# Row statistics of x made in the tail of the stage before, in a six-stage network on one core

## The chip, the core and the metric

The kernel runs on one core of a Trainium2 chip. The core has five engines with a queue of their own each: TensorE (PE, matrix products; its weight loads are listed as PEld), VectorE (DVE), ScalarE (ACT), GpSimd (POOL) and SyncE (SP, which issues the loads). They wait for one another by semaphores. The metric is the device time of one execution in microseconds.

## What is computed

x is 2 sequences of 1024 tokens with 256 features. Six stages add to it in turn, each on its layer norm:

```python
def _layernorm(x, axis=-1, eps=1e-05):
    m = jnp.mean(x, axis=axis, keepdims=True)
    v = jnp.var(x, axis=axis, keepdims=True)
    return (x - m) / jnp.sqrt(v + eps)
...
x = x + 0.5 * _L0_ffn_ref(_layernorm(x, axis=-1), ...)    # grouped experts, top 8 of 64
x = x + _L0_attn_ref(_layernorm(x, axis=-1), ...)         # causal attention, 16 heads, gated
x = x + 0.5 * _L0_ffn_ref(_layernorm(x, axis=-1), ...)    # grouped experts again
x = x + 0.5 * _L1_ffn_ref(_layernorm(x, axis=-1), ...)    # 7 routed experts and a shared one
x = x + _L1_attn_ref(_layernorm(x, axis=-1), ...)         # Mamba: convolution and state scan
x = x + 0.5 * _L1_ffn_ref(_layernorm(x, axis=-1), ...)    # routed experts again
```

The layer norm of a token needs the mean and the variance of its 256 features, and from them the inverse standard deviation. This case is about when these row statistics are made.

## The kernel before, in words

x stays in SBUF as `all_x`, 16 tiles of 128 tokens; four tiles are a block (`TB` = 4, `NBLK` = 4), so blocks 0 and 1 are the first sequence. Each stage is a function with a program per engine, written out by hand: the order in an engine's queue is the order of the code, and a wait on a semaphore holds all that stands behind it on that engine. Between two stages all engines meet at a barrier. The stages are `grouped_ffn` (names that begin with gffn), `attention` (attn), `grouped_ffn`, `routed_ffn` (rffn), `mamba` and `routed_ffn`.

Row statistics of a block are four `bn_stats` and four `bn_aggr` on VectorE, a square root on ScalarE and a reciprocal on VectorE; the results stand in `RowStats`, which all stages but mamba share. Then VectorE normalises the block (`tensor_scalar`, four instructions), TensorE turns it (`transpose`), ScalarE casts it to the upper part (`xs_hi`, `xT_hi`) and VectorE takes the rest (`xs_lo`, `xT_lo`, by the helper at L103). ScalarE evaluates a function from a table that must be loaded first (`ACT_TABLE_LOAD`); square root, exponential and silu need different ones here, casts need none of their own.

`grouped_ffn` already makes the statistics of x's first three blocks for the stage behind it, between its own products (`row_statistics`, and the reciprocal at L931). So attention and the first `routed_ffn` are called with `known` = 3: `NormAll` then normalises blocks 0 to 2 at once and makes the statistics of block 3 alone. The second `grouped_ffn` (behind attention) and the second `routed_ffn` (behind mamba) have `known` = 0 and make all of them.

In `grouped_ffn` the norm is `NormBlock`. Block 0's statistics and normalising open VectorE's queue; behind them stand the one-hot map, xs_lo, the rest of the gate weights (`cut_rest`), and the router's steps (`router_dve`). ScalarE loads the square root's table, casts small weights, takes the root (L146), loads the exponential's table, casts xs_hi, then the gate and the up weights (`cut`, L814) as their loads land. Block 1's statistics and normalising stand at VectorE's end of that start, ahead of the products of silu and up (L904) and with the spread scalars (L911); block 2's at the end of block 0's experts; block 3's at the end of block 1's. Around each of the three roots ScalarE loads the root's table and then silu's. TensorE's products of the spread scalars of step 1 (L730) wait for L911 of step 0.

In `routed_ffn` the four blocks are normalised first, then the router's logits are turned and VectorE makes the affinities (L1296), on which its top-2 choice and the search for the capacity's threshold rest. TensorE's long stretch of expert products begins around them.

Attention ends with: the last heads cast by ScalarE (L1845) and VectorE (L103), output products in two halves, and two residuals on VectorE (L1951). Mamba ends with four gatings on VectorE (L2654), output products (L2238) and two residuals (L2617).

## Time and profile before

| | us |
|---|---|
| median of 3 runs (2400.08 to 2408.77) | 2400.11 |
| profiled execution | 2391.9 |
| its span, first to last instruction | 2390.2 |

| engine | busy us | share of the span |
|---|---|---|
| TensorE | 2150.7 | 90% |
| VectorE | 1727.9 | 72% |
| ScalarE | 1124.4 | 47% |
| GpSimd | 1162.1 | 49% |

Mean granted clock of TensorE: 0.963 of 2.4 GHz. A share of busy time is a mean over six stages with different limits; what a change in one place is worth is read from the engines' timelines there. A timeline row gives the start, the duration, the engine, the line, the operation with its tiles, the count, and in brackets how long the engine sat idle before it and what ended that.

### The profile page before, as it was taken

Reading aid. Unit: us, or ns where it says so; the run is one execution under the profiler, and the core shown is the slowest. Engines: PE = TensorE matmul, PEld = TensorE weight load, DVE = VectorE, ACT = ScalarE, POOL = GpSimd, SP = SyncE. Lnnn points to the kernel's source line nnn. Section 1 sums busy time; section 2 is a strip of 40 time slices with the busy share of each in tenths; the row PEclk is TensorE's granted clock in tenths of the full one; section 3 lists DMA queues with packets and bytes.
Section 4 is the critical chain, followed back from the end, with each engine's and each line's share of the span. In section 5 each row is a group of like instructions: output and inputs, shape, how many; then the busy total and the mean of one; then the engine's idle time right before and its main releaser. Section 6 shows DMA issues by size and latency. Waiting matters only on the chain. (4 is left out here: it accounts for less than half of the span.)

```text
span 2390.2 us, 35525 instructions
## 1 busy us (share of the span) xinstructions
PE 2150.7 (90%) x11868; PEld 1643.6 (69%) x11868; DVE 1727.9 (72%) x3396; ACT 1124.4 (47%) x2208; POOL 1162.1 (49%) x1035
## 2 busy tenths in 40 slices
PE   6999879999999999999969999898897989877798
PEld 5778768888888888888857778687333334323587
DVE  6454467777776767776755553777899999998776
ACT  5333255555555555565534332432575546543431
POOL 2222365666565656665422222341277777766242
PEclk9999999999999999999989999999899989999899
DMA  3000100000000000000020000101011101010101
GB/s 111 1 1 1 46 18 1 4 12 10 1 7 10 10 1 1 1 1 2 1 76 1 1 1 1 36 21 30 23 38 33 37 28 39 32 36 22 36 21 36
DMA packets 35512, 46.94 MB, mean 20 GB/s; under 512 B 6833, under 2 KB 24497, under 8 KB 35330
## 3 DMA queue, kind: packets, MB, share of 16 engines
q1 hardware_dynamic: 35330, 44.65, 5.8%
q8 instruction: 98, 1.61, 0.3%
q14 instruction: 84, 0.69, 0.1%
HBM read 42.41 MB, written 2.23 MB: 19 GB/s over the span
## 5 line engine op out<-in xcount | busy, mean ns | idle before, releaser
L2198 POOL TENSOR_TENSOR mamba_state_times_C<-mamba_state,mamba_C_on_all 128x512 f32<-128x512 f32 x256 | 335.5, 1334 | 139.1 <-DVE mamba_state L2646 104.1
L1610 POOL TENSOR_SCALAR attn_prob<-attn_prob,attn_inv_row_sum,attn_step_gate 128x256 f32<-128x256 f32 (+7 forms) x256 | 210.5, 823 | 253.4 <-DVE attn_inv_row_sum L1932 251.2
L103 POOL TENSOR_TENSOR gffn_hiddenT_lo<-gffn_gate_up,gffn_hiddenT_hi 128x512 fp32r<-128x512 f32 x88 | 114.2, 1298 | 399.5 <-ACT gffn_hiddenT_hi L820 398.9
L1838 ACT CAST attn_probT_hi<-banks 128x512 fp32r<-128x512 f32 (+3 forms) x384 | 172.2, 484 | 234.9 <-PE banks L1727 234.9
L2266 PE MATMUL banks<-mamba_state_times_C,all_ident 128*128 128x512 f32 x512 | 263.2, 629 | 11.7 <-POOL mamba_state_times_C L2198 10.7
L2485 ACT ACTIVATE banks<-mamba_delta,mamba_A 128x512 f32<-128x512 f32 x244 | 168.1, 690 | 188.5 <-DVE mamba_state L2646 187.4
L103 DVE TENSOR_TENSOR attn_probT_lo<-banks,attn_probT_hi 128x512 fp32r<-128x512 f32 (+3 forms) x384 | 200.0, 548 | 59.0 <-ACT attn_probT_hi L1838 57.3
L1925 DVE TENSOR_REDUCE attn_row_max<-banks 128x1 f32<-128x256 f32 (+7 forms) x256 | 192.0, 750 | 65.7 <-PE banks L1718 62.8
L1830 ACT ACTIVATE attn_prob<-banks,attn_minus_max 128x256 f32<-128x256 f32 (+7 forms) x256 | 192.3, 751 | 39.2 <-DVE attn_minus_max L1927 38.6
L107 PE MATMUL banks<-attn_probT_hi,attn_v_hi 128*128 128x256 f32 (+1 forms) x640 | 184.6, 288 | 15.5 <-DVE attn_probT_lo L103 15.5
L2266 PEld LDWEIGHTS banks<-mamba_state_times_C,all_ident 128*128 128x128 f32 x512 | 97.9, 199 | 145.0 <-issue 91.3
L1727 PE MATMUL banks<-all_ident,attn_prob 128*128 128x128 f32 x1152 | 173.1, 278 | 17.8 <-DVE attn_probT_lo L103 17.8
L108 PE MATMUL banks<-attn_probT_lo,attn_v_hi 128*128 128x256 f32 (+1 forms) x640 | 180.8, 282 | 0.0
L109 PE MATMUL banks<-attn_probT_hi,attn_v_lo 128*128 128x256 f32 (+1 forms) x640 | 180.3, 282 | 0.0
L828 ACT ACTIVATE gffn_silu_gate<-banks 128x512 f32<-128x512 f32 x88 | 52.4, 597 | 254.9 <-PE banks L755 254.7
L1727 PEld LDWEIGHTS banks<-all_ident,attn_prob 128*128 128x128 f32 x1152 | 129.2, 142 | 33.5 <-issue 14.3
L2646 DVE TENSOR_TENSOR_SCAN mamba_state<-banks,mamba_last_state,mamba_state_input 128x512 f32<-128x512 f32 x122 | 148.0, 1261 | 2.9 <-ACT banks L2485 2.6
L904 DVE TENSOR_TENSOR gffn_gate_up<-gffn_silu_gate,banks 128x512 f32<-128x512 f32 x88 | 60.2, 684 | 123.9 <-ACT gffn_silu_gate L828 123.9
L2646 DVE TENSOR_TENSOR_SCAN mamba_state<-banks,mamba_state_input 128x512 f32<-128x512 f32 x122 | 141.3, 1202 | 7.0 <-ACT banks L2485 6.9
L2633 DVE TENSOR_TENSOR mamba_state_input<-mamba_delta_x,banks 128x2048 f32<-128x2048 f32 x64 | 144.5, 2258 | 0.1
L107 PEld LDWEIGHTS banks<-attn_probT_hi,attn_v_hi 128*128 128x128 f32 x640 | 122.8, 192 | 21.7 <-DVE attn_probT_lo L103 14.6
L108 PEld LDWEIGHTS banks<-attn_probT_lo,attn_v_hi 128*128 128x128 f32 x640 | 122.8, 192 | 0.0
(403 smaller groups left out, 6486.9 us busy)
## 6 DMA issues: line engine op xcount, KB each, us to landing
mamba_C_on_all<-mamba_C_rows SPq DMA_DIRECT2D x64, 256.0 KB, 3.1
rffn_w<-in_f_w SPq DMA_DIRECT2D x16, 256.0 KB, 2.8
gffn_raw_w<-in_f_gate_proj_w SPq DMA_DIRECT2D x2, 1408.0 KB, 6.5
gffn_raw_w<-in_f_up_proj_w SPq DMA_DIRECT2D x2, 1408.0 KB, 9.4
gffn_raw_w<-in_f_down_proj_w SPq DMA_DIRECT2D x2, 1408.0 KB, 7.2
all_x<-in_x SPq DMA_DIRECT2D x4, 512.0 KB, 11.1
attn_wq<-in_at_wq SPq DMA_DIRECT2D x4, 512.0 KB, 3.9
attn_wo<-in_at_wo SPq DMA_DIRECT2D x4, 512.0 KB, 4.0
```

What stands on the lines that cost most here:

```text
L103: return eng.tensor_tensor(lo, value, hi.bitcast(F32), ALU.subtract)
L107: pe.matmul(out, lhs[0], rhs[0], start=start, stop=False)
L108: pe.matmul(out, lhs[0], rhs[1], start=False, stop=False)
L109: return pe.matmul(out, lhs[1], rhs[0], start=False, stop=stop)
L1610: pl.tensor_scalar(pr, pr, rden[:, n:n + 1], step_gate[:, b, i, h:h + 1], ALU.mult, ALU.mult).then_inc(s_sp, 1)
L1727: ins = pe.transpose(turn[part % 2][:, j * P:(j + 1) * P], prob[:, n % PB, (lo + j) * P:(lo + j + 1) * P], consts["ident"][:, :])
L1830: act.activation(prob[:, n % PB, 0:(i + 1) * P], score[n % 2][:, 0:(i + 1) * P], ACT.Exp, bias=ntop[:, n:n + 1], scale=SCALE, accum_out=de ...
L1838: act.copy(pT.hi[:, lo:lo + width, i % TB * P:(i % TB + 1) * P], turn[part % 2][:, 0:width * P].rearrange("p (j q) -> p j q", j=width)).th ...
L1925: dve.tensor_reduce(top[:, n:n + 1], score[n % 2][:, 0:(i + 1) * P], AX.X, ALU.max).then_inc(s_mx, 1)
L2198: pl.tensor_tensor(hc[:, g % HCR, :], h[:, g % HR, :], call[:, g // C % CB, :], ALU.mult).then_inc(s_hc, 1)
L2266: pe.matmul(bankY[c][:, :], consts["ident"][:, :], hc[:, g % HCR, :], start=False, stop=True, skip_group_check=True).then_inc(s_y, 1)
L2646: dve.tensor_tensor_scan(h[:, g % HR, :], decay_bank(g)[:, :], inp[:, step % 2, c, :], first, ALU.mult, ALU.add).then_inc(s_h, 1)
```

## The change

Attention and mamba now make the statistics of x's first three blocks in their own tails, by a new class `LeftStats`, and every stage but those behind a `routed_ffn` is told so by `known` = 3 (the first stage has 0). `NormBlock` learns to skip what is known. On ScalarE the second `grouped_ffn` opens with the exponential's table and no second load, and its roots for blocks 0 to 2 are gone.

```diff
+class LeftStats:
+    def block(self, dve, n):
         r = self.rows
         for g in range(n * TB, n * TB + TB):
             ins = dve.bn_stats(r.bn[:, g, :], self.x[:, g, :])
...
+    def act_std(self, act):
+        r = self.rows
+        act.wait_ge(self.s_var, NBLK - 1)
+        act.activation(r.std[:, r.first], r.mv[:, r.first, 1], ACT.Sqrt, bias=self.eps[:, 0:1]).then_inc(self.s_std, 1)
...
+    def inverse(self, dve):
+        r = self.rows
+        dve.wait_ge(self.s_std, 1)
+        dve.reciprocal(r.rstd[:, r.first], r.std[:, r.first]).then_inc(self.s_rstd, 1)
...
# NormBlock.dve_stats, act_std
+        if n < self.known:
+            return
...
# NormBlock.dve_apply
+        if n >= self.known:
+            dve.wait_ge(self.s_std, n - self.known + 1)
+            dve.reciprocal(r.rstd[:, at], r.std[:, at]).then_inc(self.s_rstd, 1)
+            dve.wait_ge(self.s_rstd, n - self.known + 1)
...
# grouped_ffn, ScalarE
-                act.preload_act_table_set("sqrt_and_others")
+                act.preload_act_table_set("exp_and_others" if known else "sqrt_and_others")
...
-                act.preload_act_table_set("exp_and_others")
+                if not known:
+                    act.preload_act_table_set("exp_and_others")
...
# attention, ScalarE's tail; the same two lines end mamba's ScalarE program
                     head_hi(g, UNITS - 1)
+                    act.preload_act_table_set("sqrt_and_others")
+                    left.act_std(act)
...
# attention, VectorE's tail
                         prob_lo(g, n)
+                    dve.wait_ge(s_xa, g * 4 + 2)
+                    left.block(dve, 0)
+                    left.block(dve, 1)
                     head_lo(g, UNITS - 1)
+                    left.block(dve, 2)
                     residual(g, b, 2)
+                    left.inverse(dve)
                     residual(g, b, 3)
...
# mamba, VectorE's tail
-                for i in range(2):
-                    add_out(CHS - 1, i, psum[i])
+                dve.wait_ge(s_xa, (CHS - 1) * 2)
+                left_stats.block(dve, 0)
+                left_stats.block(dve, 1)
+                add_out(CHS - 1, 0, psum[0])
+                left_stats.block(dve, 2)
+                left_stats.inverse(dve)
+                add_out(CHS - 1, 1, psum[1])
...
# program
-            known = NBLK - 1 if s and stages[s - 1] == "F0" else 0
+            known = NBLK - 1 if s and stages[s - 1] != "F1" else 0
```

VectorE's queue where mamba ends and the last stage begins, before; `mamba_y_gated` are the gatings, `all_x` the residuals, and the branches the stage's end:

```order
2120 L2654 TENSOR_TENSOR mamba_y_gated<-banks,mamba_silu_z 128x512 x4
2121 L2617 TENSOR_TENSOR all_x<-all_x,banks 128x512 x2
2122 L2130 UNCONDITIONAL_BRANCH
2123 L1277 UNCONDITIONAL_BRANCH
2124 L207 BN_STATS all_row_bn_stats<-all_x 128x6 x4
2125 L212 BN_AGGR all_row_mean_var<-all_row_bn_stats 128x2 x4
2126 L224 RECIPROCAL all_row_rstd<-all_row_std 128x4
2127 L230 TENSOR_SCALAR rffn_silu_and_hidden<-all_x,all_row_mean_var,all_row_rstd 128x256 x4
2128 L207 BN_STATS all_row_bn_stats<-all_x 128x6 x4
2129 L212 BN_AGGR all_row_mean_var<-all_row_bn_stats 128x2 x4
2130 L103 TENSOR_TENSOR rffn_xT_lo<-banks,rffn_xT_hi 128x2x512
```

The same place in the changed kernel, from behind the gatings on:

```order
2120 L206 BN_STATS all_row_bn_stats<-all_x 128x6 x4
2121 L211 BN_AGGR all_row_mean_var<-all_row_bn_stats 128x2 x4
2122 L206 BN_STATS all_row_bn_stats<-all_x 128x6 x4
2123 L211 BN_AGGR all_row_mean_var<-all_row_bn_stats 128x2 x4
2124 L2667 TENSOR_TENSOR all_x<-all_x,banks 128x512
2125 L206 BN_STATS all_row_bn_stats<-all_x 128x6 x4
2126 L211 BN_AGGR all_row_mean_var<-all_row_bn_stats 128x2 x4
2127 L222 RECIPROCAL all_row_rstd<-all_row_std 128x12
2128 L2667 TENSOR_TENSOR all_x<-all_x,banks 128x512
2129 L2178 UNCONDITIONAL_BRANCH
2130 L1316 UNCONDITIONAL_BRANCH
2131 L268 TENSOR_SCALAR rffn_silu_and_hidden<-all_x,all_row_mean_var,all_row_rstd 128x256 x8
```

Three blocks of statistics moved from behind the branches to both sides of the first residual, and the last stage opens with eight normalising instructions.

ScalarE's queue in the start of the second `grouped_ffn`, before, from the softT cast on:

```order
1068 L628 CAST gffn_softT<-banks 128x512
1069 L146 ACT_TABLE_LOAD
1070 L146 ACTIVATE all_row_std<-all_row_mean_var,all_eps 128x4
1071 L828 ACT_TABLE_LOAD
1072 L828 ACTIVATE gffn_silu_gate<-banks 128x512 x2
```

And in the changed kernel:

```order
1068 L666 CAST gffn_softT<-banks 128x512
1069 L866 ACT_TABLE_LOAD
1070 L866 ACTIVATE gffn_silu_gate<-banks 128x512 x2
1071 L858 CAST gffn_hiddenT_hi<-gffn_gate_up 128x512
```

One table load and the root are gone from between the softT cast and silu. On VectorE the bn_stats, bn_aggr and reciprocal of block 1 are gone from the same place.

## Rows read from the trace of the kernel before

**Rows 1.** The page, its first part: busy time, share and instructions of each engine.

```profile
PE 2150.7 (90%) x11868; PEld 1643.6 (69%) x11868; DVE 1727.9 (72%) x3396; ACT 1124.4 (47%) x2208; POOL 1162.1 (49%) x1035
```

**Rows 2.** Timeline of VectorE in the last stage's start: us, duration, instruction, idle before.

```profile
2210.10 1.46 DVE L207 BATCH_NORM_STATS2 all_row_bn_stats<-all_x 128x6 f32<-128x256 f32 x4 [0.90 <-PEq L65]
...
2240.20 0.27 DVE L1296 TENSOR_TENSOR rffn_affinity<-banks,rffn_expert_bias 128x112 f32<-128x112 f32 x1 [3.70 <-PE banks L334]
```

**Rows 3.** Timeline of VectorE in the first routed stage's start, statistics known.

```profile
1499.11 2.67 DVE L230 TENSOR_SCALAR rffn_silu_and_hidden<-all_x,all_row_mean_var,all_row_rstd 128x256 f32<-128x256 f32 x8 [0.91 <-PEq L65]
...
1519.83 0.28 DVE L1296 TENSOR_TENSOR rffn_affinity<-banks,rffn_expert_bias 128x112 f32<-128x112 f32 x1 [3.71 <-PE banks L334]
```

**Rows 4.** Stretches behind both starts: us, each engine's busy time, clock, DMA.

```profile
1519.80:1662.00 142.20, 135.69 (x776) 116.64 (x776) 112.93 (x358) 44.38 (x79) 54.15 (x47) 1.00 0.05 15
...
2240.20:2382.30 142.10, 135.64 (x776) 116.60 (x776) 112.93 (x358) 44.30 (x78) 54.09 (x46) 1.00 0.05 15
```

**Rows 5.** Timeline of VectorE in the second grouped stage's start.

```profile
1214.64 1.40 DVE L135 BATCH_NORM_STATS2 all_row_bn_stats<-all_x 128x6 f32<-128x256 f32 x4 [0.89 <-PEq L65]
1216.19 0.38 DVE L140 BATCH_NORM_AGGREGATE all_row_mean_var<-all_row_bn_stats 128x2 f32<-128x6 f32 x4
...
1218.68 1.62 DVE L157 TENSOR_SCALAR gffn_xn<-all_x,all_row_mean_var,all_row_rstd 128x256 f32<-128x256 f32 x4
...
1225.85 3.38 DVE L103 TENSOR_TENSOR gffn_gate_w_lo<-gffn_raw_w,gffn_gate_w_hi 128x2816 fp32r<-128x2816 f32 x1 [1.21 <-ACT gffn_gate_w_hi L814]
...
1230.93 0.42 DVE L533 TENSOR_REDUCE gffn_row_stat<-gffn_router_probs 128x4 f32<-128x256 f32 x1 [0.90 <-ACT gffn_router_probs L617]
```

**Rows 6.** Timeline of VectorE in the scan's tail.

```profile
2200.55 0.69 DVE L2654 TENSOR_TENSOR mamba_y_gated<-banks,mamba_silu_z 128x512 f32<-128x512 f32 x1 [0.17 <-PE banks L2266]
...
2205.06 0.69 DVE L2617 TENSOR_TENSOR all_x<-all_x,banks 128x512 f32<-128x512 f32 x1 [3.81 <-PE banks L2238]
...
2208.51 0.69 DVE L2617 TENSOR_TENSOR all_x<-all_x,banks 128x512 f32<-128x512 f32 x1 [2.76 <-PE banks L2238]
```

**Rows 7.** Timeline of ScalarE where the last stage begins.

```profile
2210.06 1.28 ACT L1171 ACT_TABLE_LOAD   x1 [13.98 <-PEq L65]
```

**Rows 8.** Timeline of VectorE in attention's tail.

```profile
1205.18 0.69 DVE L103 TENSOR_TENSOR attn_headsT_lo<-banks,attn_headsT_hi 128x512 fp32r<-128x512 f32 x1 [5.32 <-ACT attn_headsT_hi L1845]
...
1209.16 0.69 DVE L1951 TENSOR_TENSOR all_x<-all_x,banks 128x512 f32<-128x512 f32 x1 [3.29 <-PE banks L109]
```

**Rows 9.** Weight loads of the second grouped stage: SyncE's timeline; us to landing.

```profile
1216.16 0.47 SPq L447 DMA_DIRECT2D gffn_raw_w<-in_f_gate_proj_w  x1
...
gffn_raw_w<-in_f_gate_proj_w SPq DMA_DIRECT2D x1, 1408.0 KB, 6.4
gffn_raw_w<-in_f_up_proj_w SPq DMA_DIRECT2D x1, 1408.0 KB, 9.3
```

**Rows 10.** Timeline of ScalarE there, casts of the gate and up weights.

```profile
1223.28 2.54 ACT L814 CAST gffn_gate_w_hi<-gffn_raw_w 128x2816 fp32r<-128x2816 f32 x1
...
1228.04 2.54 ACT L814 CAST gffn_up_w_hi<-gffn_raw_w 128x2816 fp32r<-128x2816 f32 x1
```

**Rows 11.** Timeline of VectorE at block 1 of that stage.

```profile
1245.44 1.38 DVE L135 BATCH_NORM_STATS2 all_row_bn_stats<-all_x 128x6 f32<-128x256 f32 x4
...
1250.96 0.68 DVE L911 TENSOR_TENSOR gffn_gate_up<-gffn_gate_up,banks 128x512 f32<-128x512 f32 x1
```

**Rows 12.** Timeline of ScalarE at block 1.

```profile
1247.71 1.28 ACT L828 ACT_TABLE_LOAD   x1
...
1249.00 1.08 ACT L828 ACTIVATE gffn_silu_gate<-banks 128x512 f32<-128x512 f32 x2
```

**Rows 13.** Timeline of TensorE at block 1.

```profile
1246.19 0.40 PE L755 MATMUL banks<-gffn_softT,gffn_gate_of_mask 128*128 128x512 f32 x1
...
1251.69 0.39 PE L730 MATMUL banks<-gffn_scalar_partsT,gffn_group_to_rows 128*128 128x512 bf16 x1 [3.74 <-DVE gffn_gate_up L911]
```

**Rows 14.** The stretch behind that wait: busy times, granted clock after POOL's.

```profile
1251.70:1255.20 3.50, 3.50 (x21) 3.48 (x22) 1.65 (x3) 1.60 (x2) 1.27 (x1) 0.55 0.00 0
```

More of the change, by code:

```diff
@@ L112, with __init__ @@
 class NormBlock:
-    def __init__(self, pool, x, psum, consts, rows, loaded=None):
-        self.x, self.psum, self.c, self.rows, self.loaded = x, psum, consts, rows, loaded
+    def __init__(self, pool, x, psum, consts, rows, known, loaded=None):
+        self.x, self.psum, self.c, self.rows, self.known, self.loaded = x, psum, consts, rows, known, loaded
         self.xn = pool.sb("xn", [P, TB, D])
@@ L184, in __init__ @@
         self.std, self.rstd = pool.sb("row_std", [P, NT]), pool.sb("row_rstd", [P, NT])
+        self.first = slice(0, NT - TB)
+class LeftStats:
+    def __init__(self, pool, x, rows, eps):
+        self.x, self.rows, self.eps = x, rows, eps
+        self.s_bn, self.s_var = pool.sem("left_bn_stats"), pool.sem("left_var_ready")
+        self.s_std, self.s_rstd = pool.sem("left_std_ready"), pool.sem("left_rstd_ready")
+        self.mark = pool.sem("left_mark")
+    def block(self, dve, n):
+        r = self.rows
+        for g in range(n * TB, n * TB + TB):
+            ins = dve.bn_stats(r.bn[:, g, :], self.x[:, g, :])
+        ins.then_inc(self.s_bn, 1)
+        dve.wait_ge(self.s_bn, n + 1)
+        alone(dve, self.mark)
+        for g in range(n * TB, n * TB + TB):
+            ins = dve.bn_aggr(r.mv[:, g, :], r.bn[:, g, :])
+        ins.then_inc(self.s_var, 1)
+    def act_std(self, act):
[3 more added lines that the diff above has]
+    def inverse(self, dve):
+        r = self.rows
+        dve.wait_ge(self.s_std, 1)
+        dve.reciprocal(r.rstd[:, r.first], r.std[:, r.first]).then_inc(self.s_rstd, 1)
 class NormAll:
@@ L342, in load_tokens, with grouped_ffn @@
                  x_dram[rows, :].rearrange("(t p) d -> p t d", p=P)).then_inc(loaded[n], 16)
-def grouped_ffn(nc, stage, x, psum, consts, w, rows, x_dram=None, loaded=None):
+def grouped_ffn(nc, stage, x, psum, consts, w, rows, known, x_dram=None, loaded=None):
     G, GS, I = 8, 8, 176
@@ L356, in grouped_ffn @@
         s_lp, s_lt, s_lg = pool.sem("logitsT_products"), pool.sem("logitT_ready"), pool.sem("logits_turned")
-        norm = NormBlock(pool, x, psum.pair(0), consts, rows, loaded)
+        norm = NormBlock(pool, x, psum.pair(0), consts, rows, known, loaded)
         xs = norm.xs
@@ L1424, in attention @@
         norm = NormAll(pool, x, psum, consts, prob, xT, rows, known)
+        left = LeftStats(pool, x, rows, consts["eps"])
         raw_gate, wgate = pool.sb("gate_w", [P, KD, 2 * H]), Split(pool, "gate_w", [P, KD, 2 * H])
@@ L2079, in mamba @@
         s_ys, s_op, s_xa = pool.sem("y_gated"), pool.sem("out_products"), pool.sem("residual_added")
+        left_stats = LeftStats(pool, x, rows, consts["eps"])
         bankBC, bankX, bankA, bankY = psum[0], psum[1], psum[2:4], psum[4:8]
@@ L2570, in _ @@
                         take_z(k, which, bankX)
+                act.preload_act_table_set("sqrt_and_others")
+                left_stats.act_std(act)
             @block.vector
@@ L2801, in program @@
         for s, stage in enumerate(stages):
-            known = NBLK - 1 if s and stages[s - 1] == "F0" else 0
+            known = NBLK - 1 if s and stages[s - 1] != "F1" else 0
             if stage == "F0":
-                grouped_ffn(nc, f"gffn{s}", x, psum, consts, w0, rows, a["x"], None if s else loaded)
+                grouped_ffn(nc, f"gffn{s}", x, psum, consts, w0, rows, known, a["x"], None if s else loaded)
             elif stage == "A":
@@ L2807, in program @@
             elif stage == "M":
-                mamba(nc, f"mamba{s}", x, psum, consts, wm)
+                mamba(nc, f"mamba{s}", x, psum, consts, wm, rows)
             elif stage == "F1":
```

11 lines of the change are left out of this document (5 added, 6 removed).

## The prediction, made before the changed kernel ran

> **What bounds the kernel now.** The page's busy shares come first: TensorE is busy for 90% of the span, VectorE for 72% [rows 1], so over the long stretches only TensorE's work could shorten the kernel, and this change removes none of it. It touches the places where TensorE has nothing to do yet: the starts of stages. So I read, for the two starts that change, each engine's timeline, and for every wait what ended it. The last stage (routed experts, behind the scan) opens with bn_stats at 2210.10 us, and its router's affinities, the first step that all later work of the router hangs on, come at 2240.20 [rows 2]: 30.10 us, in which statistics, the square root on ScalarE, normalising, turning and casting follow one another for four blocks. The same stage at its first use already has the statistics of three blocks; it opens with eight normalising instructions at 1499.11 and reaches the affinities at 1519.83 [rows 3], 20.72 us. From there to the end the two are alike: 142.20 and 142.10 us, TensorE busy for 135.69 and 135.64, clock 1.00 in both [rows 4]. The third place is the grouped experts behind attention: bn_stats at 1214.64, first normalising at 1218.68 [rows 5].
>
> **Base.** The sum is made against the profiled execution, 2391.9 us (span 2390.2 us, with 1.7 us around it). The median of the runs shown, 2400.11 us, lies 8.2 us above it; a saving is taken off either unchanged.
>
> **Part 1, the last stage.** Its start becomes the start that the trace holds at 1499.11, instruction for instruction on VectorE (the order of the changed kernel shows it). Saved: 30.10 - 20.72 = 9.38 us. The gate weights' load is issued at the stage's start in both cases and is inside both numbers. Bounds: 9.0 and 9.8, as the clock at the start may fall a little differently. What is behind it is alike [rows 4], so nothing is late next.
>
> **Part 2, the scan's tail, which pays for part 1.** Added on VectorE: three blocks of 4 bn_stats and 4 bn_aggr, and a reciprocal. A block takes from 1214.64 to 1216.19 + 0.38 = 1216.57, so 1.93 us, of which some 0.07 overlaps with the next instruction [rows 5]. Two blocks (3.8 us) go behind the last gating, which ends at 2200.55 + 0.69 = 2201.24; the residual behind them waits for TensorE's output products until 2205.06 anyway, 3.81 us of idle time [rows 6]. Cost 0, with no slack to speak of; up to 0.3 if the bn_stats take the 1.46 us that some do. Queued behind these two blocks is the residual of the first two tiles, and nobody waits for that but block 2 and the stage's end. Block 2 runs from 2205.7 to 2207.6; then ScalarE's square root (the round trip there and back is 0.4 us, an estimate) and the reciprocal 0.18 end at 2208.2, and the last residual could not start before 2208.51 [rows 6]. ScalarE is idle for 13.98 us before 2210.06 [rows 7], so its table load lies there. If these covers were gone, the price would be 3 blocks, 5.8 us. I take 0, range 0 to 0.4.
>
> **Part 3, attention's tail.** Two blocks (3.8 us) stand ahead of the last cast of the heads, which waits 5.32 us for ScalarE; block 2 (1.9 us) ahead of a residual that waits 3.29 us [rows 8]. Both are covered with 1.4 us to spare, and the reciprocal with it. TensorE waits for the cast (output products) and would be late only if the two blocks outlasted the 5.32. ScalarE is idle there, and its table load and square root cost nothing. Cost 0.
>
> **Part 4, the grouped experts' start.** Removed: 4 bn_stats, 4 bn_aggr, the wait for the square root, the reciprocal. Normalising moves from 1218.68 to the stage's start, 4.04 us earlier [rows 5]. Little of it survives, since the weights take its place. The gate weights' load is issued at 1216.16 and lands 6.4 us later, at 1222.56 [rows 9]; ScalarE now casts them at 1223.28 [rows 10], so the cast can move by 0.72 us and no more, and VectorE's rest of the gate weights (1225.85, behind that cast [rows 5]) with it. Then VectorE's router step is 0.7 us earlier. The exponential behind it had to wait for ScalarE's cast of the up weights, which runs from 1228.04 to 1230.58 [rows 10]; these weights, issued about 0.5 us behind the gate's, land 9.3 us after that, at 1226.0 [rows 9], so that cast now ends at 1228.5 and the exponential starts when VectorE's step ends, 1229.4. The row behind it, at 1230.93 with 0.90 us of idle time [rows 5], moves to 1229.87. From there VectorE is the chain up to 1245, nearly without idle time: 1.06 us earlier. Bounds: 0 (TensorE waits longer ahead of the mask products, may run them at 1.2 GHz, and hands the picked experts over later) and 1.3.
>
> **Part 5, block 1 in the same stage.** At 1245.44 VectorE did bn_stats, bn_aggr, waited, took the reciprocal and normalised; meanwhile ScalarE loaded the square root's table, then from 1247.71 silu's (1.28 us), and silu started at 1249.00 [rows 11, 12]. Without them silu's table is loaded right behind the softT cast, long before TensorE's gate products are there; these started at 1246.19 and lasted 0.40 [rows 13], so they end at 1245.5 with the 1.06. Silu 0.60, product 0.7, VectorE's softT copy 0.7, and the product L911, which ran at 1250.96, runs at about 1247.4. TensorE waited 3.74 us for it and went on at 1251.69 [rows 13]; it goes on at 1248.1. So 3.57 us in all, of which 1.06 was counted: 2.5 us more. Bounds 1.8 and 2.9.
>
> On the table loads the Trainium skill speaks against me. The page ScalarE: Activation LUTs, section What ACT_TABLE_LOAD costs, gives 1.28 us for the load and about 1.38 us of drain beside it, 2.66 us for every switch. By that, silu's table would be ready only near 1246.3, and part 5 would be worth 1.6 instead of 2.5. The trace's row has silu start 1.29 us after its load began, so I go by the row.
>
> **Part 6, the clock behind that wait.** From 1251.7 to 1255.2 the granted clock is 0.55, that is mostly 1.2 GHz; TensorE had been waiting 3.74 us just before, and it is busy for all of the 3.50 us [rows 13, 14]. With the wait down to 1.2 us I expect it to stay at 2.4 GHz: the same work then takes 3.50 x 0.55 = 1.93, at most 1.57 less. Some of that is lost in fixed casts between; I take 1.4, bounds 0 and 1.57.
>
> Blocks 2 and 3 of this stage: TensorE runs the down products meanwhile, so block 2's removed statistics save nothing; block 3 is unchanged.
>
> **Sum.** 9.38 + 0 + 0 + 1.06 + 2.5 + 1.4 = 14.3 us. Profiled execution 2391.9 - 14.3 = 2377.6; against the median 2400.1 - 14.3 = 2385.8 us, a ratio of 0.994. A measurement of this kernel can tell about 0.5% (12.0 us) from no change, and the forecast lies just beyond it.
>
> **Rivals.**
> 1. The stage behind attention gives only part 5, since the weights' loads and the low clock take the rest: 9.4 + 2.5 = 11.9 us, 2388.2. For it: the landing at 1222.56 already eats 3.3 of 4.04 us. Against: both clock and loads would have to fall badly.
> 2. The scan's tail does not hide its blocks: VectorE's two blocks outlast 3.81 us, or the reciprocal waits for ScalarE and holds the last residual. One or two blocks of 1.9 show: 14.3 - 3.8 = 10.5, 2389.6. For it: no slack in the first gap, 0.3 us in the second. Against: the blocks' durations are those of rows.
> 3. Slower: TensorE enters the last stage's long stretch from a shorter start and its clock does not come back. Work done at 1.2 instead of 2.4 GHz takes twice as long, so it decides when 14.3 us worth of full-speed work, 28.6 us of time, is done at 1.2 GHz; with 60 us of such time the kernel takes 2400.1 - 14.3 + 30 = 2415.8. Against it: the start that is copied leads into 142.20 us at clock 1.00 [rows 4].
> 4. The change does not do what it says (statistics made twice, or still waited for): 2400. The order shows that the instructions are gone from the stages' starts.
>
> **How the numbers follow.** Forecast (12.7 to 15.5 us saved) 0.56; rival 1, 0.20; rival 2, 0.12; more than 15.5, 0.07; rival 3, 0.03; rival 4, 0.02. The runs before spread from 2391.9 to 2408.8, so a median can land some us off even where the sum holds; the range takes that in, 2377 to 2395. Faster by over 0.5% needs 12.0 us: most of the forecast's share (0.47), all of the 0.07, a third of rival 1 and little of rival 2, together 0.62; slower by over 0.5%, 0.03; the rest, 0.35.
>
> **What would show it.** Part 1: affinities 20.7 us after the last stage's first VectorE instruction. Part 2: the scan's two residuals still 3.4 us apart, and 3.8 us behind the last gating. Part 4: gate cast right at the load's landing, about 8 us behind the stage's start (8.7 before). Part 5: TensorE's wait for L911 near 1.2 us instead of 3.74. Part 6: clock near 1.0 behind it. The prediction is wrong if either tail grows by over 1 us, or if the first start is not 9 us shorter.

## The result, and the profile after

| | before | changed |
|---|---|---|
| median, in the same comparison (6 runs each) | 2400.84 us (2397.31 to 2410.39) | 2383.57 us (2380.11 to 2387.37) |
| ratio, 95% interval | | 0.9924 [0.9901, 0.9948] |
| profiled execution | 2391.9 us, span 2390.2 | 2382.28 us, span 2380.6 |

The changed kernel is faster by 17.3 us by the medians (12.5 to 23.8 by the interval); the two profiled executions differ by 9.6 us only. The page's first part, which answers to [rows 1], hardly moved: TensorE is busy for 5.8 us less, VectorE for 2.9 us more.

```profile
PE 2144.9 (90%) x11838; PEld 1642.3 (69%) x11868; DVE 1730.8 (73%) x3392; ACT 1122.0 (47%) x2202; POOL 1165.3 (49%) x1035
```

So the difference is read stage by stage. SyncE issues a stage's first load when the stage begins; these rows of its timeline (us, duration, line, tile) are the starts of the last four stages and the end. First the kernel before, then the changed one.

```profile
1214.59 0.38 SPq L444 DMA_DIRECT2D gffn_router_w<-in_f_gate_w  x1
...
1499.06 0.37 SPq L1109 DMA_DIRECT2D rffn_gate_w<-in_f_gate_w  x1
...
1662.01 0.38 SPq L2133 DMA_DIRECT2D mamba_conv_w<-in_mb_conv_w  x1
...
2210.06 0.38 SPq L1109 DMA_DIRECT2D rffn_gate_w<-in_f_gate_w  x1
...
2382.26 0.39 SPq L2815 DMA_DIRECT2D out_x<-all_x  x1
```

```profile
1214.71 0.38 SPq L482 DMA_DIRECT2D gffn_router_w<-in_f_gate_w  x1
...
1495.57 0.37 SPq L1148 DMA_DIRECT2D rffn_gate_w<-in_f_gate_w  x1
...
1659.13 0.38 SPq L2181 DMA_DIRECT2D mamba_conv_w<-in_mb_conv_w  x1
...
2209.90 0.38 SPq L1148 DMA_DIRECT2D rffn_gate_w<-in_f_gate_w  x1
...
2372.65 0.40 SPq L2870 DMA_DIRECT2D out_x<-all_x  x1
```

Differences of neighbouring rows are the stages' lengths. Between the two executions: up to attention's end +0.12, grouped experts 284.47 to 280.86 (-3.61), first routed experts +0.61, scan 548.05 to 550.77 (+2.72), last routed experts 172.20 to 162.75 (-9.45). The sum is -9.61. The stages that the change touches lost 13.06 us, and the scan, whose code differs only in its tail, took some of it back. The experiments below say whether that is the change's doing.

**The last stage** (VectorE's timeline) answers to [rows 2] and now reads like [rows 3]:

```profile
2209.95 2.35 DVE L268 TENSOR_SCALAR rffn_silu_and_hidden<-all_x,all_row_mean_var,all_row_rstd 128x256 f32<-128x256 f32 x7 [0.94 <-PEq L65]
...
2230.53 0.28 DVE L1335 TENSOR_TENSOR rffn_affinity<-banks,rffn_expert_bias 128x112 f32<-128x112 f32 x1 [3.70 <-PE banks L372]
```

20.58 us from the first instruction to the affinities, instead of 30.10.

**The scan's tail** (VectorE, then ScalarE) answers to [rows 6]:

```profile
2200.36 0.69 DVE L2704 TENSOR_TENSOR mamba_y_gated<-banks,mamba_silu_z 128x512 f32<-128x512 f32 x1 [0.17 <-PE banks L2314]
2200.96 1.39 DVE L206 BATCH_NORM_STATS2 all_row_bn_stats<-all_x 128x6 f32<-128x256 f32 x4
...
2204.32 0.38 DVE L211 BATCH_NORM_AGGREGATE all_row_mean_var<-all_row_bn_stats 128x2 f32<-128x6 f32 x4
2204.86 0.69 DVE L2667 TENSOR_TENSOR all_x<-all_x,banks 128x512 f32<-128x512 f32 x1 [0.17 <-PE banks L2286]
...
2207.76 0.23 DVE L222 RECIPROCAL all_row_rstd<-all_row_std 128x12 f32<-128x12 f32 x1 [0.37 <-ACT all_row_std L217]
2208.31 0.69 DVE L2667 TENSOR_TENSOR all_x<-all_x,banks 128x512 f32<-128x512 f32 x1 [0.32 <-PE banks L2286]
```

```profile
2207.42 0.31 ACT L217 ACTIVATE all_row_std<-all_row_mean_var,all_eps 128x12 f32<-128x12 f32 x1 [10.39 <-DVE all_row_mean_var L211]
```

The idle 3.81 us before the first residual are 0.17 now, the 2.76 before the second 0.32 and 0.37. Both residuals still wait for TensorE, 4.50 us behind the last gating (4.51 before) and 3.45 us apart (3.45 before). Attention's tail, which answers to [rows 8], has the same picture with more slack: 1.55 and 1.43 us of idle time are left.

```profile
1205.27 0.69 DVE L103 TENSOR_TENSOR attn_headsT_lo<-banks,attn_headsT_hi 128x512 fp32r<-128x512 f32 x1 [1.55 <-ACT attn_headsT_hi L1885]
...
1209.24 0.69 DVE L1993 TENSOR_TENSOR all_x<-all_x,banks 128x512 f32<-128x512 f32 x1 [1.43 <-PE banks L109]
```

**The grouped experts' start** did not go as forecast. VectorE's timeline, which answers to [rows 5] and [rows 11]:

```profile
1214.76 3.16 DVE L162 TENSOR_SCALAR gffn_xn<-all_x,all_row_mean_var,all_row_rstd 128x256 f32<-128x256 f32 x4 [0.91 <-PEq L65]
...
1225.42 3.51 DVE L103 TENSOR_TENSOR gffn_gate_w_lo<-gffn_raw_w,gffn_gate_w_hi 128x2816 fp32r<-128x2816 f32 x1 [3.17 <-ACT gffn_gate_w_hi L852]
...
1230.20 0.42 DVE L571 TENSOR_REDUCE gffn_row_stat<-gffn_router_probs 128x4 f32<-128x256 f32 x1 [0.48 <-ACT gffn_router_probs L655]
...
1238.88 0.42 DVE L593 TENSOR_SCALAR gffn_flat<-banks 128x256 f32<-128x256 f32 x1 [1.25 <-PE banks L698]
...
1249.34 0.69 DVE L943 TENSOR_TENSOR gffn_gate_up<-gffn_silu_gate,banks 128x512 f32<-128x512 f32 x1 [1.91 <-ACT gffn_silu_gate L866]
```

The four normalising instructions take 3.16 us instead of 1.62. L571 is 0.85 us earlier in the stage than before, but then VectorE waits 1.25 us for the picked experts (L593), where it had no idle time at all before. TensorE's timeline says why: it waits 2.38 us for the gate weights' rest where it waited 0.65 before, and what comes behind runs slowly.

```profile
1228.98 0.41 PE L107 MATMUL banks<-gffn_gate_w_hi,gffn_mask_windows_hi 128*64 128x176 f32 x1 [2.38 <-DVE gffn_gate_w_lo L103]
...
1251.40 0.39 PE L768 MATMUL banks<-gffn_scalar_partsT,gffn_group_to_rows 128*128 128x512 bf16 x1 [1.33 <-DVE gffn_gate_up L950]
```

The same 8 us of the stage, 12 to 20 us behind its start (the clock is the number behind POOL's), before and changed:

```profile
1226.59:1234.59 8.00, 6.53 (x45) 4.74 (x44) 6.64 (x20) 4.12 (x5) 0.00 (x0) 0.90 0.00 0
```

```profile
1226.71:1234.71 8.00, 5.73 (x29) 5.30 (x30) 7.03 (x22) 3.43 (x4) 0.00 (x0) 0.50 0.00 0
```

Clock 0.50 is 1.2 GHz all the way: 29 matmuls in the stretch instead of 45. And 29 to 35 us behind the start, where silu waits for TensorE (the 1.91 us at L943), the clock is down again, at 0.72:

```profile
1243.71:1249.71 6.00, 5.34 (x22) 3.92 (x23) 3.93 (x13) 2.47 (x3) 0.00 (x0) 0.72 0.01 2
```

### The profile page after: what moved, and what is told of

Read it like the earlier page. It is cut to its first block and busy times, and to the rows that moved or that the text cites. A ratio compares the mean times of both kernels' runs of the same rounds, so it can differ in the third digit from the quotient of the medians.

```text
span 2380.6 us, 35482 instructions
## 1 busy us (share of the span) xinstructions
PE 2144.9 (90%) x11838; PEld 1642.3 (69%) x11868; DVE 1730.8 (73%) x3392; ACT 1122.0 (47%) x2202; POOL 1165.3 (49%) x1035
## 3 DMA queue, kind: packets, MB, share of 16 engines
q8 instruction: 98, 1.61, 0.3%
## 5 line engine op out<-in xcount | busy, mean ns | idle before, releaser
L107 PE MATMUL banks<-attn_probT_hi,attn_v_hi 128*128 128x256 f32 (+1 forms) x640 | 184.6, 288 | 15.5 <-DVE attn_probT_lo L103 15.5
L1767 PEld LDWEIGHTS banks<-all_ident,attn_prob 128*128 128x128 f32 x1152 | 129.4, 143 | 33.5 <-issue 14.4
L943 DVE TENSOR_TENSOR gffn_gate_up<-gffn_silu_gate,banks 128x512 f32<-128x512 f32 x88 | 60.3, 685 | 123.4 <-ACT gffn_silu_gate L866 123.4
```

Source lines behind the costliest of these rows:

```text
L107: pe.matmul(out, lhs[0], rhs[0], start=start, stop=False)
L1767: ins = pe.transpose(turn[part % 2][:, j * P:(j + 1) * P], prob[:, n % PB, (lo + j) * P:(lo + j + 1) * P], consts["ident"][:, :])
```

## The experiments

Times are medians; the ratio is against the kernel before on the same chip. Each group of four kernels (1 and 2, 3 to 6, 7 and 8 with pool_again) ran on one chip. Stage lengths are from each kernel's own profiled execution, differences of SyncE's rows as above; "grouped" is the grouped experts' stage behind attention.

| run | median us | ratio [95%] | grouped | scan | last |
|---|---|---|---|---|---|
| before, first look | 2400.84 | | 284.47 | 548.05 | 172.20 |
| before_again | 2397.06 | 1.000 [0.999, 1.0011] | 284.44 | 550.97 | 173.33 |
| tails_only | 2394.30 | 0.9991 [0.9971, 1.0011] | 284.40 | 546.49 | 172.71 |
| scan_only | 2393.22 | 0.9965 [0.9947, 0.9983] | 284.28 | 550.87 | 162.71 |
| attn_only | 2395.50 | 0.9986 [0.9969, 1.0003] | 280.60 | 551.03 | 172.79 |
| block0_only | 2388.62 | 0.9961 [0.9944, 0.9977] | 285.07 | 551.00 | 162.76 |
| changed, first look | 2383.57 | 0.9924 [0.9901, 0.9948] | 280.86 | 550.77 | 162.75 |
| after_again | 2385.48 | 0.9945 [0.9927, 0.9964] | 278.00 | 546.46 | 162.76 |
| after_third | 2380.63 | 0.9933 [0.9906, 0.9959] | 280.79 | 550.90 | 162.74 |
| pe_kept_busy | 2384.82 | 0.9958 [0.9941, 0.9974] | 281.13 | 551.17 | 162.70 |
| pool_behind_xn | 2381.27 | 0.9925 [0.9911, 0.9939] | 277.74 | 550.98 | 162.72 |
| pool_again | 2382.55 | 0.9938 [0.9917, 0.9959] | 280.48 | 546.51 | 162.74 |
| gate_by_act | 2390.66 | 0.9965 [0.9949, 0.9982] | 283.52 | 551.07 | 162.72 |
| pool_and_act | 2388.66 | 0.9956 [0.9939, 0.9973] | 286.83 | 546.58 | 162.73 |

**1. before_again and after_again: which stage lengths repeat.** Both unchanged.

> The kernel before, once more, unchanged. It gives a second look at the stages' lengths, which the comparison of two single executions needs: the two profiled executions shown so far differ by 9.6 us, the medians by 17.3 us. Theory: stage for stage the lengths repeat within 0.5 us (grouped experts behind attention 284.5 us, first routed experts 163.0, last routed experts 172.2), and only the scan varies, by some us (548.1 in the first look), with the clock at its start. Rival: the lengths of all stages vary alike, in proportion. Median expected 2400, ratio to itself 1.000 within 0.002.

> The changed kernel, once more, unchanged. The first look had 280.9 us for the grouped experts behind attention, 163.6 and 162.8 for the routed experts, 550.8 for the scan. Theory: all but the scan repeat within 0.5 us; the 2.7 us by which the scan was longer than in the kernel before are its own spread (the clock at its start was 0.69 in one stretch instead of 0.83) and come out differently here. Rival: the changed kernel makes the scan longer by 2.7 us each time, and this comes back. Ratio 0.992 to 0.995.

Measured: the scan is 551 or 546.5 us long, whatever the kernel, and was 548.05 once. The difference lies at its start, and in the granted clock there: the stretch from its first load to its second row of C took 144.5 us in the first look of before, 147.1 in before_again and 142.9 in after_again, and behind it the lengths agree to 0.5 us. The clock 16 to 32 us behind the scan's start, before_again and then after_again:

```profile
1678.03:1694.03 16.00, 13.59 (x25) 4.70 (x24) 11.36 (x24) 9.65 (x15) 0.00 (x0) 0.83 0.00 0
```

```profile
1681.67:1697.67 16.00, 12.96 (x27) 4.14 (x26) 12.82 (x26) 11.40 (x18) 0.43 (x1) 0.90 0.00 1
```

So the +2.72 us of the first comparison are no effect of the change. The theory missed in two places: the grouped experts took 278.00 us once, not within 0.5 us of 280.86, and the last stage of the kernel before 173.33 instead of 172.20. Over all 14 executions the first stage, whose code is the same in all of them, varied too (283.4 to 288.1 us), and attention with the added tail (926.9 to 933.2). A single execution can't be compared with another to better than some 10 us. Its stages can be compared, each to within the spread that its own code shows.

**2. scan_only and attn_only: the two halves.** The edit of the first; the second is its mirror image, with the scan's tail as before.

```
-            known = NBLK - 1 if s and stages[s - 1] != "F1" else 0
+            known = NBLK - 1 if s and stages[s - 1] in ("F0", "M") else 0
...
-                    dve.wait_ge(s_xa, g * 4 + 2)
-                    left.block(dve, 0)
-                    left.block(dve, 1)
                     head_lo(g, UNITS - 1)
-                    left.block(dve, 2)
                     residual(g, b, 2)
-                    left.inverse(dve)
...
```

> Half of the change: only the scan leaves the statistics of three blocks, to the last routed experts; attention and the grouped experts behind it are as before. By the sum of the prediction (parts 1 and 2) this half is worth 9.4 us: the last stage 162.8 us long instead of 172.2, grouped experts 284.5 as before, time about 2391, ratio 0.996. Rival: the last stage's gain is given back before the end, then under 5 us.

> The other half: only attention leaves the statistics, to the grouped experts; the scan and the last stage are as before. By the prediction's parts 4 to 6 this half is worth 4.96 us; by the first trace of the changed kernel 3.6 us (280.9 instead of 284.5 us for the grouped experts). Time about 2396, ratio 0.998. Rival: the stage starts of the two halves hang together (clock) and the half is worth nothing alone.

Measured: 2397.28 x 0.0035 = 8.4 us for the scan's half, 2397.28 x 0.0014 = 3.4 us for attention's, together 11.8 us, beside 13.2 us for the whole change in the same comparison. The intervals are wide (4.1 to 12.7 us for the scan's half, and attention's includes 1.000), so the stage lengths carry the reading: 162.71 us for the last stage and 280.60 for the grouped experts, each within 0.3 us of the changed kernel's first look and each without the other half. The last stage's gain stays to the end, and the halves do not depend on each other.

**3. tails_only: the price of the tails.** Both tails leave the statistics, and nobody uses them.

```
-            known = NBLK - 1 if s and stages[s - 1] != "F1" else 0
+            known = NBLK - 1 if s and stages[s - 1] == "F0" else 0
```

> Only the cost: attention's and the scan's tails leave the statistics of three blocks, as in the changed kernel, but the stages behind them make all four again, as in the kernel before. By parts 2 and 3 of the prediction the tails are free: time as before, ratio 1.000 within 0.001, last stage 172.2 to 173.3 us, grouped experts 284.4; scan's residuals 3.4 us apart. Rival 2: a block of 1.9 us shows in the scan's tail, or one in attention's, then 2 to 4 us more than before, ratio 1.001 to 1.0016.

Measured: 0.9991, and 1.000 lies in the interval. Its upper end, 1.0011, would still admit 2.6 us, so the rows decide. VectorE's rows of the scan's tail, whose last gating starts at 2200.26:

```profile
2204.77 0.69 DVE L2667 TENSOR_TENSOR all_x<-all_x,banks 128x512 f32<-128x512 f32 x1 [0.17 <-PE banks L2286]
2208.22 0.69 DVE L2667 TENSOR_TENSOR all_x<-all_x,banks 128x512 f32<-128x512 f32 x1 [0.33 <-PE banks L2286]
```

4.51 and 3.45 us, as without the added work. In attention's tail 1.57 and 1.43 us of idle time are left, as in the changed kernel. Rival 2 of the prediction falls.

**4. block0_only: part 4 without parts 5 and 6.**

```
-                grouped_ffn(..., x, psum, consts, w0, rows, known, a["x"], ...)
+                grouped_ffn(..., x, psum, consts, w0, rows, min(known, 1), a["x"], ...)
```

> The changed kernel, but the grouped experts behind attention take only block 0's statistics from attention's tail and make those of blocks 1 to 3 themselves (all tails and the last stage as changed). It holds part 4 of the prediction without parts 5 and 6. By part 4 the grouped experts take 284.5 - 1.06 = 283.4 us. By the theory from the first trace of the changed kernel (normalising 3.16 us instead of 1.6, then the mask products at clock 0.50) part 4 is worth nothing or costs 0.6: 284.5 to 285.1. What is left to 280.9 or 278.0 is parts 5 and 6.

Measured: 285.07 us, 0.67 more than the mean of 284.40 over the four executions with the old code in this stage (before, before_again, tails_only, scan_only: 284.28 to 284.47). By its total, part 4 is worth nothing. By its rows it is worth 0.9 us. At the picked experts (L593) this kernel is 0.85 us ahead of the kernel before, 22.83 us behind the stage's start instead of 23.68, without idle time. At a product of silu and up near the stage's end it is still 0.90 ahead, 260.78 instead of 261.68. From that product to the stage's end it takes 24.29 us, the kernel before 22.79. First block0_only:

```profile
1240.74 0.42 DVE L593 TENSOR_SCALAR gffn_flat<-banks 128x256 f32<-128x256 f32 x1
...
1478.69 0.69 DVE L943 TENSOR_TENSOR gffn_gate_up<-gffn_silu_gate,banks 128x512 f32<-128x512 f32 x1 [2.04 <-ACT gffn_silu_gate L866]
```

The same product before:

```profile
1476.27 0.69 DVE L904 TENSOR_TENSOR gffn_gate_up<-gffn_silu_gate,banks 128x512 f32<-128x512 f32 x1 [2.04 <-ACT gffn_silu_gate L828]
```

And 264 to 272 us behind the start, block0_only and then before:

```profile
1481.91:1489.91 8.00, 5.83 (x37) 5.84 (x37) 1.46 (x3) 2.90 (x5) 2.54 (x2) 0.79 0.01 2
```

```profile
1478.59:1486.59 8.00, 5.83 (x46) 5.26 (x45) 1.93 (x4) 3.31 (x5) 2.56 (x2) 1.00 0.01 2
```

The 1.5 us lost there belong to a fall of the clock 240 us behind the place that was changed. So the length that the theory named (284.5 to 285.1) came out by luck. With one execution it stays open whether this fall comes back with the same code. At the same product the changed kernel stood at 258.07 us in its first look and at 255.21 in after_again: the statistics of blocks 1 and 2 bring another 2.7 or 5.6 us.

**5. pe_kept_busy: is it the clock?** Six matmuls that nobody reads, in TensorE's 2.38 us of waiting.

```
                 for step in (2, 3, 4):
                     router_pe(pe, 0, step, True)
+                for _ in range(6 if known else 0):
+                    pe.matmul(psum[FILL_BANKS[0]][0:E, :], wrouter.hi[:, 0, :], xs.hi[:, 0, 0, :], start=True, stop=True)
                 fill(0)
```

> The changed kernel, with six extra matmuls (64x512 out, into the bank that the first mask product overwrites) on TensorE in the grouped experts' start behind attention, where it otherwise waits 2.38 us for the gate weights' rest. Nothing else changes, the output either. Theory (the low clock ate part 4): the mask products and the first gate products then run at clock 1.00, as in the kernel before, the picked experts come 1.5 to 2 us earlier and VectorE does not wait 1.25 us for them: grouped experts 278 to 279.5 us instead of 280.9. Rival (weights and VectorE set the time, not the clock): 280.9 or more.

Measured: the wait for the picked experts is gone (L593 starts 22.82 us behind the stage's start, without idle time, instead of 24.17), and TensorE goes on behind the product L950 at 33.86 us instead of 36.69. But the unchanged code reached 22.82 and 33.86 too, in after_again, so one execution can't give the six matmuls the credit. Nor did the mask products run at 1.00: the clock stayed at 0.50 until 16 us and came back then (0.81, then 1.00), where in after_again it was 0.72 from 12 us on. A low stretch came at 56 to 62 us, where the changed kernel has none:

```profile
1273.16:1279.16 6.00, 5.75 (x17) 4.44 (x19) 1.47 (x3) 1.10 (x2) 1.28 (x1) 0.72 0.00 0
```

Another came at 140 to 150 us. The stage took 281.13 us, 3.1 more than after_again with the same 34 us at its head: 1.6 for each of the two. A third cost nothing. From 23 to 29 us behind the start, pe_kept_busy and then after_again:

```profile
1240.16:1246.16 6.00, 5.87 (x38) 5.01 (x38) 5.14 (x15) 1.51 (x4) 0.00 (x0) 0.72 0.77 240
```

```profile
1246.41:1252.41 6.00, 4.38 (x38) 3.58 (x38) 5.14 (x15) 1.41 (x4) 0.00 (x0) 1.00 0.75 240
```

TensorE was busy for 1.5 us more of this stretch, out of idle time that it had, and the first product of silu and up (L943) came at 31.79 us in both. My number (278 to 279.5) missed, and the median, 0.9958, is no better than the changed kernel's. As a remedy this fails.

What does tie the late experts to the clock are the eight executions that have this start with the weights loaded by SyncE. In all of them TensorE begins the mask products 14.0 to 14.3 us behind the start and VectorE reaches L571 (or the same row under another number) at 15.2 to 15.5 us. They differ in the clock from 12 to 20 us:

| execution | clock, 12 to 20 us | L593 starts at | its idle time |
|---|---|---|---|
| changed, first look | 0.50 | 24.17 | 1.25 |
| after_third | 0.50 | 24.10 | 1.19 |
| attn_only | 0.51 | 23.99 | 1.07 |
| pool_again | 0.57 | 23.80 | 1.16 |
| block0_only | 0.68 | 22.83 | none |
| pool_behind_xn | 0.68 | 22.53 | none |
| pe_kept_busy | 0.70 | 22.82 | none |
| after_again | 0.79 | 22.82 | none |

At 0.50 a mask product takes 0.35 us, in the kernel before, where the clock was up, 0.24. This is after_again over the 8 us:

```profile
1235.41:1243.41 8.00, 5.73 (x35) 5.30 (x36) 7.03 (x22) 3.47 (x4) 0.00 (x0) 0.79 0.00 0
```

**6. pool_behind_xn, pool_again: who slows the normalising?**

```
             def _(pl):
+                if known:
+                    pl.wait_ge(norm.s_xn, 1)
                 pl.memset(nought[:, :], 0.0).then_inc(s_cz, 1)
```

> The changed kernel, with GpSimd's first work in the grouped experts' start (memsets and casts of noughts) held back until VectorE has normalised block 0. Theory (the two engines get in each other's way): the four normalising instructions take 1.4 us instead of 3.16, turned x and the router's products come 1.7 us earlier; the time hardly changes, since the gate weights' landing comes later than both (at most 0.3 us off the stage), and TensorE waits longer, some 4 us, for the gate weights' rest. Rival (instruction loading or something else at the stage's start makes the 3.16 us): they stay at 3.16.

> GpSimd's first work held back until block 0 is normalised, a second time: 277.7 us for the grouped experts and a ratio of 0.9925 in the first. Theory A (earlier turning and router's products move the low clock off the mask products): 277.7 again, 3.2 us below the changed kernel's 280.9, ratio about 0.9925 beside 0.9935 to 0.9945. Theory B (it only happened on the short one of the two lengths): 281, ratio as the changed kernel's.

In the changed kernel, GpSimd's timeline at the stage's start has these rows beside VectorE's 3.16 us:

```profile
1214.86 0.95 POOL L521 MEMSET gffn_scalar_partsT<- 128x1024 bf16 x1
1215.76 1.36 POOL L526 CAST gffn_mask_windows_hi<-gffn_nought 128x560 fp32r<-128x560 f32 x2
1217.07 1.36 POOL L526 CAST gffn_mask_windows_lo<-gffn_nought 128x560 fp32r<-128x560 f32 x2
```

With them held back (VectorE, pool_behind_xn):

```profile
1222.26 1.38 DVE L162 TENSOR_SCALAR gffn_xn<-all_x,all_row_mean_var,all_row_rstd 128x256 f32<-128x256 f32 x4 [0.91 <-PEq L65]
```

1.38 us instead of 3.16, in both runs. It is GpSimd's work beside it that costs 1.8 us: beside the memset one of the four instructions took 1.19 us, the others, beside the casts, 0.73 each. The bn_stats that stood in this place before took 1.40 us [rows 5], 1.04 of them beside the same memset and 0.36 beside the casts, so they do not suffer, and removing them put an instruction that does under GpSimd's work. The Trainium skill, page SBUF — State Buffer, section Who interferes with whom, says that VectorE and GpSimd share one pair of ports under an exclusive lock. The trace agrees in that the one slows the other, 3.16 us with and 1.38 without; that the ports are the reason no run here shows. The stage took 277.74 us once and 280.48 the other time. As theory B had it, these are the changed kernel's own two lengths (278.00; 280.79 and 280.86), each 0.3 us shorter. So the edit is worth 0.3 us: x is ready earlier, but the gate weights' cast still waits for their load (2.88 us, against 1.86 in the changed kernel).

**7. after_third: the two lengths again.** Unchanged.

> The changed kernel, unchanged, a third time, beside the three variants of it that follow, on one chip. The grouped experts behind attention took 280.9 us in one execution and 278.0 in another, with the clock back to 1.00 from 20 us or from 17 us behind the stage's start. Theory: the same kernel has both, so this execution gives one of the two again; ratio 0.9935 within 0.002. Rival: 278.0 was a single outlier.

Measured: 280.79 us, the longer one, with the same clock (0.50 until 20 us, and again near 0.6 from 30 to 34 us). Of the three looks at the changed kernel two are long and one short.

**8. gate_by_act and pool_and_act: the weights earlier.** SyncE issues the two loads no longer. The second kernel has the edit of 6 too.

```
             def _(act):
+                if known:
+                    load_gate_up(act)   # the two loads that SyncE issued behind three small ones
                 act.preload_act_table_set(...)
```

> The changed kernel, but in the grouped experts behind attention ScalarE's queue issues the loads of the gate and up weights at the stage's start, instead of SyncE's behind three small loads. Theory (with the statistics gone, the gate weights' landing is what bounds the start): landing 1.5 us earlier, ScalarE's gate cast at about 6.7 us behind the start instead of 8.1, VectorE's gate rest and all behind it 1.2 to 1.5 us earlier, stage 279.5 instead of 280.9, if the clock falls alike. Rival (the small loads ahead are not what the large ones wait for, or ScalarE's issue delays the router's cast as much): no change in the landing, 280.9.

> Both: GpSimd's first work behind the normalising, and gate and up weights issued by ScalarE's queue. Theory: x's chain (1.7 us) and the weights (1.5 us) are both earlier, so the two gains add to what neither gives alone: gate rest at 9.5 us behind the start instead of 10.7, grouped experts about 276.3 us, ratio 0.992. Rival: the clock falls elsewhere and takes it back, 278 to 281.

Measured: 283.52 and 286.83 us, both worse than any look at the changed kernel, though the intervals of the ratios overlap with after_third's. Neither theory nor rival had the main reason. The DMA issues of gate_by_act (KB, us to landing):

```profile
gffn_raw_w<-in_f_gate_proj_w ACTq DMA_DIRECT2D x1, 1408.0 KB, 6.5
gffn_raw_w<-in_f_up_proj_w ACTq DMA_DIRECT2D x1, 1408.0 KB, 9.7
gffn_router_w<-in_f_gate_w SPq DMA_DIRECT2D x1, 64.0 KB, 2.1
gffn_mask_up_w<-in_f_mask_up_w SPq DMA_DIRECT2D x1, 64.0 KB, 9.4
gffn_inv_map_i<-in_f_inv_map SPq DMA_DIRECT2D x1, 16.0 KB, 6.3
```

The gate weights landed 6.5 us behind the stage's start instead of 8.1, but the mask's 64 KB took 9.4 us instead of 2.2, though they were issued on another queue, since 2.8 MB were ahead of them. ScalarE's in-order queue holds the mask's cast ahead of x's: it waited 7.82 us there, and x's cast came 10.8 us behind the start instead of 5.3. L593 follows at 26.75 us, instead of 24.17 in the changed kernel's first look. Of the stage's 2.7 us more, 1.1 are there when TensorE goes on (37.79 us instead of 36.69), and the rest is a low stretch at 60 us, as in the kernel before. Up to there pool_and_act has the same course (26.84, 37.89); its further 3.3 us are two low stretches more, at 85 and at 211 us. The Trainium skill, page DMA: Bandwidth & Descriptors, section Issuing engines are not separate DMA queues, says that loads run on the same 16 engines and interleave whoever issues them; by these landings, that holds here.

## Why the prediction was right, and where it was wrong

The forecast was 14.3 us, ratio 0.994; three comparisons gave 0.9924, 0.9945 and 0.9933, on average 0.9934, or 15.8 us of 2398.8. The time is within the range, on the faster side. By stages, with means over the executions that share a stage's code (four with before's; for the grouped experts the three of the changed kernel and attn_only): grouped experts 284.40 to 280.06, -4.3; last stage 172.76 to 162.74, -10.0. That is 14.3 to 14.4 us too; the rest to 15.8 is within what the intervals allow. That it meets the forecast to 0.1 us is luck: the last stage gave 0.6 us more than its part and the grouped experts 0.6 less, and theirs has a gain of 1.6 in it that was not forecast.

- **Base.** "A saving is taken off either unchanged" held for the medians, not for the two profiled executions, which differ by 9.6 us only: that of before was a short one in the scan (548.05 us, where before_again had 550.97).
- **Part 1** (9.38 us, bounds 9.0 and 9.8): the first start is 20.58 us long, as forecast (20.72), so -9.52 in the first look. The mean of -10.0 is past the upper bound, since "from there to the end the two are alike" [rows 4] holds for the execution shown, not for all: in three of four looks at before's code the clock was down to 0.84 to 0.89 somewhere between 36 and 50 us behind the stage's start, in no look at the changed code. Rival 3 went the other way: the clock came back sooner. At 6 to 15 us of the stage it was 1.00 instead of 0.51:

```profile
2215.90:2224.90 9.00, 6.04 (x32) 2.88 (x31) 7.92 (x19) 5.45 (x10) 2.08 (x2) 1.00 0.14 41
```

- **Part 2** (0) and **part 3** (0): right, with 0.17 and 0.32 us left in the scan's tail; tails_only shows it by itself. The square root and the reciprocal fitted in as worked out (reciprocal forecast to end at 2208.2, it ended at 2207.99).
- **Part 4** (-1.06): the term went wrong by its lower bound. The steps up to L571 are right: the cast starts at the load's landing, 8.14 us behind the start ("about 8"), and L571 came 0.85 earlier. Behind it, "from there VectorE is the chain up to 1245, nearly without idle time" holds only where the clock came back in time: L593 0.86 us earlier in after_again, 0.85 in block0_only. In two of three looks at the changed kernel it does not hold: TensorE had waited 2.38 us, ran the mask products at 1.2 GHz, and handed over the picked experts late. I had named this as the lower bound, and put it at 0. It was +0.49 (L593 24.17 us behind the start instead of 23.68) and +0.42, wrong in sign. The 3.16 us of normalising, which I had not seen either, cost 0.3 us.
- **Part 5** (-2.5): the wait for the product is 1.33 instead of 3.74 us, as said. In the long executions most of it was already spent: TensorE went on at 36.69 us instead of 37.10, so from L593 to there -0.90, as silu waited for products made at 1.2 GHz. In after_again the clock was up there, and the same distance shrank by 2.38. The rule by which part 5 would be worth 1.6 (the Trainium skill, ScalarE: Activation LUTs, What ACT_TABLE_LOAD costs) did not decide. In the first look silu's load begins 3.3 us ahead of silu, which waits for TensorE. In after_again silu started 1.86 us after its load began, less than the page's 2.66, and it was TensorE that it waited for; the 2.38 is nearer to 2.5.

```profile
1252.71 1.28 ACT L866 ACT_TABLE_LOAD   x1
1254.57 0.60 ACT L866 ACTIVATE gffn_silu_gate<-banks 128x512 f32<-128x512 f32 x1 [0.58 <-PE banks L793]
```

- **Part 6** (-1.4): right, and at its upper bound. From TensorE's going on to the mask's rest (VectorE, 47.28 us behind the start before) another 1.6 us were saved in both kinds of execution.
- **Not in the sum:** behind 47 us a further 1.6. Before, the clock falls once more at 60 us, behind a wait of 2.15 us; in the changed kernel the wait is as long and the clock stays. Before and changed, 58 to 66 us behind the start:

```profile
1272.59:1280.59 8.00, 5.85 (x20) 4.04 (x19) 3.96 (x17) 1.10 (x2) 1.28 (x1) 0.79 0.00 0
```

```profile
1272.71:1280.71 8.00, 6.92 (x31) 5.39 (x33) 3.65 (x6) 2.69 (x5) 2.59 (x2) 1.00 0.00 0
```

The four terms of the grouped experts, in us against before's first look (VectorE's L593, TensorE's going on, the mask's rest, the stage's end):

| | to L593 | to going on | to mask's rest | to the end | sum |
|---|---|---|---|---|---|
| predicted | -1.06 | -2.5 | -1.4 | 0 | -4.96 |
| changed, first look | +0.49 | -0.90 | -1.61 | -1.59 | -3.61 |
| after_again | -0.86 | -2.38 | -1.62 | -1.61 | -6.47 |

In after_again parts 4 to 6 are there, each to 0.2 us and in sum to 0.1 (4.86), and the unforeseen 1.6 come on top. In the other two the low clock ate 2.8 us of parts 4 and 5, which the unforeseen 1.6 partly hid: the stage's total was nearer to my number than its terms were. Rival 1 (part 5 alone) is not what they show either: they kept part 6 and lost most of part 5. The probability of "faster by over 0.5%" (0.62) fits a change of 0.6 to 0.7%.

**Open:** why the clock falls behind some waits of 1.3 to 2.4 us and not behind others as long, and so why the changed kernel has two lengths of this stage. It differs between executions of the same code, and neither the six matmuls nor the moved work settled it. With it stays open whether the fall 264 us behind block0_only's stage start is that code's or that execution's.

## What to carry to other kernels

Copying a start that the trace already holds elsewhere gives a size that can be trusted (9.5 us for 9.4 forecast), and idle time that is named row by row can be filled to 0.2 us. Where removed work uncovers a wait for a load, TensorE's idle time ahead of its next products grows, and the clock behind it must be counted as a term of its own, not as a bound at 0. Where a stage's total says that a step is worth nothing, compare the two executions row by row: a fall of the clock far behind the step can hide it. Before moving an instruction to a stage's start, look at what GpSimd does there; before moving a load ahead, look at which small loads it passes and what stands behind these in the in-order queues.

## What the runs showed of the hardware

- Four normalising instructions (128x256, f32, from and to SBUF) took 3.16 us beside GpSimd's memset and casts, 1.38 without them; four bn_stats in the same place took 1.40, 1.04 beside the memset and 0.36 beside the casts.
- 64 KB issued on SyncE's queue landed after 2.2 us behind 80 KB of small loads, and after 9.4 with 2.8 MB issued just before on ScalarE's queue.
- The scan's length took one of two values, 546.5 or 551 us, in 13 of 14 executions; with 546.5 the stage ahead of it was some 1.3 us longer (164.3 to 165.0 us instead of 162.8 to 163.7).
- A short stretch of low clock cost 1.5 to 1.6 us where TensorE's work set the time, and nothing where TensorE had idle time (pe_kept_busy, 23 to 29 us). The same code had them in different places: the scan's two lengths and the grouped experts' two are such patterns, repeated in several executions to 0.4 us.
